# Weight turning and scale rows moved to the front of TensorE's order, second softmax moved among the state-space quarters

## What was changed

The products that make the scale rows and the turning of the integer weights stand first on TensorE, with their copies on ScalarE before the first softmax; the eight diagonals get a buffer each, inside rows not yet written. The convolution is done in two pairs around the second quarter's products, its rows and the second softmax stand between the sines, exponentials and operands of the third and fourth quarter, and VectorE reads the convolution's maxima before the third operands. VectorE's copies of the state-space rows come last, behind the statistics of component 4.

```diff
         selT = sb("selT", [P, B, L])
         wi = [sb(f"wi{n}", [P, IT, L], BF16) for n in range(4)]
         wnat = [hs[:, n * IT:(n + 1) * IT] for n in range(4)]
-        diag = sb("diag", [P, 2, P])
+        diag = hs[:, TILES - 4:TILES - 2].rearrange("p a (n t) -> p a n t", t=P)
 
         ldt = sb("ldt", [P, 2, H_SSM])
         lam = sb("lam", [P, 2])
...
-        ctmp = diag[:].rearrange("p a h -> p (a h)")
...
-        s_conv, s_xcT = sem("conv_rows_ready"), sem("conv_transposed")
+        s_cv, s_conv, s_xcT = sem("conv_products"), sem("conv_rows_ready"), sem("conv_transposed")
...
             ssm_sines(1)
             ssm_exps(0)
             ssm_exps(1)
+            def conv_rows(b):
+                act.wait_ge(s_cv, b + 1)
+                act.activation(hs[:, b * COMPS + 3], ps[b][:], ACT.Identity, bias=convb[:]).then_inc(s_conv, 1)
+
+            def soft_rows(k, b):
+                act.wait_ge(s_tp, (2 + 2 * k) * B + b + 1)
+                act.copy(hs[:, b * COMPS + 2 * (k + 1)], ps[4 * k + b][:]).then_inc(s_ev, 1)
+
+            def turned_shares(k, b):
+                act.wait_ge(s_tp, (1 + 2 * k) * B + b + 1)
+                act.copy(selT[:, b], ps[4 + b][:]).then_inc(s_ev, 1)
+
             for n in range(4):
                 weight_ints(n)
+            for n in range(2):
+                act.wait_ge(s_swr, IT * (n + 1))
+                act.copy(swrow[:, n], ps[6 + n][:]).then_inc(s_swe, 1)
+            for n in range(4):
+                for i in range(IT):
+                    m = n * IT + i
+                    act.wait_ge(s_wtp, m + 1)
+                    act.copy(wTq[n][:, i], ps[m % 4][:].bitcast(BF16)[:, 0:L]).then_inc(s_wev, 1)
             softmax(0, lambda t: emb[:, t])
             for b in range(B):
                 act.wait_ge(s_tp, b + 1)
                 act.copy(xT[:, b, 2:], ps[b][:]).then_inc(s_ev, 1)
             ssm_copies(0)
             softmax_shares(0)
+            conv_rows(0)
+            conv_rows(1)
+            ssm_sines(2)
             ssm_copies(1)
             for b in range(B):
-                act.wait_ge(s_tp, B + b + 1)
-                act.copy(selT[:, b], ps[4 + b][:]).then_inc(s_ev, 1)
-            ssm_sines(2)
+                turned_shares(0, b)
+            ssm_exps(2)
+            conv_rows(2)
+            conv_rows(3)
             ssm_sines(3)
-            ssm_exps(2)
             ssm_exps(3)
-            for n in range(4):
-                for i in range(IT):
-                    m = n * IT + i
-                    act.wait_ge(s_wtp, m + 1)
-                    act.copy(wTq[n][:, i], ps[m % 4][:].bitcast(BF16)[:, 0:L]).then_inc(s_wev, 1)
+            softmax(1, lambda t: ps[4 + t // TT][:, (t % TT) * P:(t % TT + 1) * P])
             for b in range(B):
-                act.wait_ge(s_tp, 2 * B + b + 1)
-                act.copy(hs[:, b * COMPS + 2], ps[4 + b][:]).then_inc(s_ev, 1)
+                soft_rows(0, b)
+            softmax_shares(1)
+            ssm_copies(2)
             for b in range(B):
-                act.wait_ge(s_tp, 3 * B + b + 1)
-                act.activation(hs[:, b * COMPS + 3], ps[b][:], ACT.Identity, bias=convb[:]).then_inc(s_conv, 1)
-            softmax(1, lambda t: ps[4 + t // TT][:, (t % TT) * P:(t % TT + 1) * P])
-            ssm_copies(2)
+                turned_shares(1, b)
+            soft_rows(1, 0)
+            soft_rows(1, 1)
             ssm_copies(3)
-            softmax_shares(1)
-            for b in range(B):
-                act.wait_ge(s_tp, 4 * B + b + 1)
-                act.copy(selT[:, b], ps[4 + b][:]).then_inc(s_ev, 1)
-            for b in range(B):
-                act.wait_ge(s_tp, 5 * B + b + 1)
-                act.copy(hs[:, b * COMPS + 4], ps[b][:]).then_inc(s_ev, 1)
-            for n in range(2):
-                act.wait_ge(s_swr, IT * (n + 1))
-                act.copy(swrow[:, n], ps[4 + n][:]).then_inc(s_swe, 1)
+            soft_rows(1, 2)
+            soft_rows(1, 3)
 
         @block.tensor
         def _(pe):
...
                     mm = pe.matmul(out, A[:, h], X0[:, h, 0:STEPS_J], start=True, stop=True)
                 mm.then_inc(s_kmm, 1)
 
+            def conv(b):
+                pe.wait_ge(s_ev, b + 1)
+                for k in range(3):
+                    mm = pe.matmul(ps[b][:], convw[:, k], xT[:, b, k:k + L], start=k == 0, stop=k == 2)
+                mm.then_inc(s_cv, 1)
+
+            def turn_shares(b):
+                for t in range(TT):
+                    mm = pe.transpose(ps[4 + b][:, t * P:(t + 1) * P], sel[:, b * TT + t], ident[:])
+                mm.then_inc(s_tp, 1)
+
             pe.wait_ge(s_const, 96)
+            pe.wait_ge(s_ones, 2)
+            for m in range(2 * IT):
+                pe.wait_ge(s_diag, m + 1)
+                pe.matmul(ps[6 + m // IT][:, (m % IT) * P:(m % IT + 1) * P], ones[:], diag[:, m // IT, m % IT],
+                          start=True, stop=True).then_inc(s_swr, 1)
+            for n in range(4):
+                pe.wait_ge(s_wint, n + 1)
+                for i in range(IT):
+                    m = n * IT + i
+                    if m >= 4:
+                        pe.wait_ge(s_wev, m - 3)
+                    for o in range(IT):
+                        mm = pe.transpose(ps[m % 4][:].bitcast(BF16)[:, o * P:(o + 1) * P],
+                                          wi[n][:, o, i * P:(i + 1) * P], identb[:])
+                    mm.then_inc(s_wtp, 1)
             ssm_products(0)
             for b in range(B):
                 pe.wait_ge(s_x, b + 1)
+                pe.wait_ge(s_wev, 16 - 3 + b)
                 for t in range(TT):
                     mm = pe.transpose(ps[b][:, t * P:(t + 1) * P], emb[:, b * TT + t], ident[:])
                 mm.then_inc(s_tp, 1)
+            conv(0)
+            conv(1)
+            pe.wait_ge(s_swe, 2)
             ssm_products(1)
             for b in range(B):
                 pe.wait_ge(s_sel, TT * (b + 1))
                 if b % 2 == 0:
                     pe.wait_ge(s_kev, 2 + b)
-                for t in range(TT):
-                    mm = pe.transpose(ps[4 + b][:, t * P:(t + 1) * P], sel[:, b * TT + t], ident[:])
-                mm.then_inc(s_tp, 1)
-
-            pe.wait_ge(s_ones, 2)
-            for n in range(4):
-                pe.wait_ge(s_wint, n + 1)
-                for i in range(IT):
-                    m = n * IT + i
-                    if m < 4:
-                        pe.wait_ge(s_ev, m + 1)
-                    else:
-                        pe.wait_ge(s_wev, m - 3)
-                    for o in range(IT):
-                        mm = pe.transpose(ps[m % 4][:].bitcast(BF16)[:, o * P:(o + 1) * P],
-                                          wi[n][:, o, i * P:(i + 1) * P], identb[:])
-                    mm.then_inc(s_wtp, 1)
-
-            for b in range(B):
-                pe.wait_ge(s_ev, B + b + 1)
-                pe.matmul(ps[4 + b][:], spos[:, 0], selT[:, b], start=True, stop=True).then_inc(s_tp, 1)
-
-            for b in range(B):
-                pe.wait_ge(s_wev, 16 - 3 + b)
-                for k in range(3):
-                    mm = pe.matmul(ps[b][:], convw[:, k], xT[:, b, k:k + L], start=k == 0, stop=k == 2)
-                mm.then_inc(s_tp, 1)
+                turn_shares(b)
+            conv(2)
+            conv(3)
             for b in range(B):
                 pe.wait_ge(s_conv, b + 1)
-                pe.wait_ge(s_ev, 2 * B + b + 1)
+                pe.wait_ge(s_ev, B + b + 1)
                 for t in range(TT):
                     mm = pe.transpose(ps[4 + b][:, t * P:(t + 1) * P], hs[:, b * COMPS + 3, t * P:(t + 1) * P], ident[:])
                 mm.then_inc(s_xcT, 1)
+            for b in range(B):
+                pe.matmul(ps[b][:], spos[:, 0], selT[:, b], start=True, stop=True).then_inc(s_tp, 1)
+            pe.wait_ge(s_ev, 2 * B + 2)
             ssm_products(2)
-            ssm_products(3)
             for b in range(B):
                 pe.wait_ge(s_sel, NT + TT * (b + 1))
-                for t in range(TT):
-                    mm = pe.transpose(ps[4 + b][:, t * P:(t + 1) * P], sel[:, b * TT + t], ident[:])
-                mm.then_inc(s_tp, 1)
-            for b in range(B):
+                turn_shares(b)
+
+            def soft(b):
                 pe.wait_ge(s_ev, 3 * B + b + 1)
-                if b % 2 == 0:
-                    pe.wait_ge(s_kev, 6 + b)
-                pe.matmul(ps[b][:], spos[:, 1], selT[:, b], start=True, stop=True).then_inc(s_tp, 1)
-
-            pe.wait_ge(s_ev, 4 * B)
-            for m in range(2 * IT):
-                pe.wait_ge(s_diag, m + 1)
-                pe.matmul(ps[4 + m // IT][:, (m % IT) * P:(m % IT + 1) * P], ones[:], diag[:, m % 2],
-                          start=True, stop=True).then_inc(s_swr, 1)
+                pe.matmul(ps[4 + b][:], spos[:, 1], selT[:, b], start=True, stop=True).then_inc(s_tp, 1)
+
+            soft(0)
+            soft(1)
+            pe.wait_ge(s_ev, 3 * B)
```

(37 more changed lines are left out.)

## The program it belongs to

```python
K = jnp.einsum('chn,hnl->chl', Wc, jnp.exp(P)).real       # component 0: state-space kernel
x = emb_table[sequences] * sqrt(128) + positional_encoding
x = jnp.transpose(x, (0, 2, 1))                           # component 1
xc = conv_general_dilated(x_pad, conv_w) + conv_b         # component 3, three taps

def softpos_axis1(x, spos):
    sel = jax.nn.softmax(x[:, :n_subpos, :], axis=1)
    return concatenate([x, einsum('bjt,jk->bkt', sel, spos)], axis=1)
y0 = softpos_axis1(x, spos0)                              # its second half: component 2
y1 = softpos_axis1(xc, spos1)                             # its second half: component 4

def _quant_weight(w):                                     # for q, k, v and o
    s = max(abs(w), axis=-1) / Q_MAX
    return clip(round(w / s)) * s
...
h = h + attention(_layernorm(h)); h = h + mixture_of_experts(_layernorm(h))
```

## Where the time went without the edit

| what | us |
|---|---|
| median of three runs | 1580.78 |
| profiled execution, its own time | 1577.52 |
| span of its trace | 1575.7 |
| VectorE busy, whole span | 1186.9 (75%) |
| TensorE matmul busy, whole span | 1240.8 (79%) |
| ScalarE busy, whole span | 859.7 (55%) |
| end of the row stage's last instruction | 167.06 |

### Profiler output for the unedited kernel

One profiled execution on the slowest core, in us unless ns is written; L12 is line 12 of the kernel. 1 busy time (PEld: TensorE's weight loads), 2 busy tenths in 40 slices (PEclk: granted clock), 3 DMA queues, 4 the chain that ended last, 5 costly groups with the idle time before them and its releaser, 6 DMA issues. The chain is left out here.

```text
span 1575.7 us, 30172 instructions
## 1 busy us (share of the span) xinstructions
PE 1240.8 (79%) x10197; PEld 721.0 (46%) x10318; DVE 1186.9 (75%) x2043; ACT 859.7 (55%) x1832; POOL 368.5 (23%) x229
## 2 busy tenths in 40 slices
PE   0249438738999999999999988546449999999997
PEld 0245314312434444444444333134347777777775
DVE  7985899978878888888888878669865555555553
ACT  3676374522767677777777667864114443444432
POOL 4000110021333333333331012010022233222321
PEclk9959668966999999999999999858669999999999
DMA  5000305997567677776665674375359999999982
GB/s 169 0 0 1 118 1 178 302 240 187 160 171 197 198 199 196 202 199 190 190 163 127 113 171 130 89 135 164 137 190 354 309 304 312 316 310 313 303 280 34
DMA packets 115038, 289.68 MB, mean 184 GB/s; under 512 B 19943, under 2 KB 54759, under 8 KB 104613
## 3 DMA queue, kind: packets, MB, share of 16 engines
q1 hardware_dynamic: 90300, 207.46, 43.4%
q0 software_dynamic: 23712, 81.28, 19.2%
q10 hardware_dynamic: 960, 0.17, 0.1%
HBM read 203.60 MB, written 85.08 MB: 183 GB/s over the span
## 5 line engine op out<-in xcount | busy, mean ns | idle before, releaser
L1519 ACT ACTIVATE pT<-p 128x512 f32<-128x512 f32 x800 | 422.1, 607 | 177.7 <-PE p L1409 101.8
L1481 DVE TENSOR_REDUCE mxa<-p 128x1 f32<-128x512 f32 x640 | 409.2, 682 | 101.2 <-PE p L1391 100.6
L1391 PE MATMUL p<-ks,qs 96*128 96x512 bf16 x640 | 254.3, 400 | 34.5 <-DMA vs<-d_v 24.1
L1409 PE MATMUL p<-qs,ks 128*128 128x512 bf16 x560 | 215.7, 385 | 29.3 <-DMA qs<-nmT 17.3
L1427 PE MATMUL p<-pT,vs 128*32 128x128 f32 (+1 forms) x2560 | 206.6, 440 | 1.4 <-ACT pT L1519 1.4
L2199 PE MATMUL p<-x,w 128*128 128x256 bf16 (+1 forms) x1728 | 145.5, 246 | 0.0
L2199 PEld LDWEIGHTS p<-x,w 128*128 128x128 bf16 x1728 | 133.5, 98 | 13.8
L1427 PEld LDWEIGHTS p<-pT,vs 128*32 128x32 f32 x2560 | 66.9, 109 | 153.6 <-issue 108.5
L2169 POOL DMA_INDIRECT out<-yo,slot_row x47 | 74.6, 1587 | 267.3 <-DVE yo L2312 255.9
L1391 PEld LDWEIGHTS p<-ks,qs 96*128 96x128 bf16 x640 | 62.3, 97 | 138.4 <-DVE mxa L1481 49.6
L1359 POOL CAST xT<-xT 128x2048 bf16<-128x2048 f32 x24 | 45.4, 1890 | 299.2 <-PE p L1427 287.3
(11 more groups left out here) (421 smaller groups left out, 1981.1 us busy)
## 6 DMA issues: line engine op xcount, KB each, us to landing
w<-d_w SPq DMA_DIRECT2D x18, 2048.0 KB, 9.5
d_w<-xT POOLq DMA_DIRECT2D x24, 1024.0 KB, 6.4
shared<-d_w SPq DMA_DIRECT2D x10, 2048.0 KB, 7.7
w<-d_w SPq DMA_DIRECT2D x18, 1024.0 KB, 10.3
xT<-in_w1T POOLq DMA_DIRECT2D x16, 1024.0 KB, 10.6
qs<-d_q SPq DMA_DIRECT2D x192, 80.0 KB, 3.6
ks<-d_k SPq DMA_DIRECT2D x192, 80.0 KB, 3.8
d_v<-xT SPq DMA_DIRECT2D x20, 512.0 KB, 4.6
```

The lines of the kernel that those rows point to most:

```text
L1391: mm = pe.matmul(out, qs[u][0:STACK, h, q], ks[u][0:STACK, h, 0:512], start=True, stop=True)
L1409: mm = pe.matmul(out, ks[u][:, h, k], qs[u][:, h, 0:512], start=True, stop=True)
L1481: dve.tensor_reduce(mxa[u][:, h, qt:qt + 1], bank, AX.X, ALU.max, negate=True).then_inc(s_mfree, 1)
L1519: act.activation(dst, ps[:, second_bank(c, s)], ACT.Exp).then_inc(s_p, 1)
```

## Timing with the edit

Change in run time: -1.5%.

The changed kernel took 1558.76 us (median of four runs, 1557.2 to 1562.96) against 1581.62 us before (four runs, 1579.75 to 1584.54). The ratio is 0.985, 95% interval 0.9825 to 0.9876: 1.5% faster. The traced execution took 1557.2 us, its span is 1555.4 us.

The account below looks back on a forecast made before the run. VectorE bounds the row stage, and the kernel follows; of 24 us of waits, 23 us go (stage end near 144 us), less 5 us for a low TensorE clock: 18 us saved, 1562.5 us, range 1556 to 1570.

Parts of the forecast that it names:

- The bound: Row stage: VectorE is the busiest engine and its waits behind 104 us, 24 us, are what can be won.
- The prediction's other side: Row stage: TensorE at low clock throughout and its strict order string engines together again; with 2 us of diagonals, 1586 us.
- The name of the wait: VectorE behind 104 us: waits 11.04 us until the second softmax is through and TensorE reaches the diagonals.
- The diagonals: VectorE between 20 and 104 us: eight scale-row products' diagonals, now early, delay it about 2 us.
- The weight copies: ScalarE ahead of the first softmax: 7.89 us of weight copies fit into its 14.43 us wait.
- The mis-sized term: First two convolutions: half-speed TensorE costs about 5 us more, turned rows hold VectorE 2 to 8 us; 5 us off gain.
- Switching tables: ScalarE in the row stage: changes between sines and exponentials once more each way, in slack.

## Afterwards

### Why the prediction was right

**The bound.** The prediction took VectorE as what sets the row stage's length, and its waits, some 24 us, as all that can be won. That held. VectorE's waits behind 100 us fell from 25.3 to 2.6 us, and the stage ended 23.6 us earlier (143.48 instead of 167.06 us). The kernel's median fell by 22.9 us, from 1581.62 to 1558.76 us. The prediction's other side, that the engines' strict orders string together again and give 1586 us, didn't come: one wait of 2.63 us is what is left of that.

**The main cause.** In the old order the second softmax's exponentials began when VectorE had only 7.2 us of statistics left to do beside them:

```profile
136.76 7.21 DVE L654 BATCH_NORM_STATS2 bst<-hs 128x6 f32<-128x512 f32 x12
136.87 0.37 ACT L363 ACTIVATE sel<-p,negmax 128x128 f32<-128x128 f32 x1 [2.27 <-DVE negmax L648]
```

So VectorE waited out the rest of its chain, shares, turns, products and copies, for 11.04 us. The change makes that chain run beside the operands of the third and fourth quarter (exponentials from 112.43 us). With the softmax alone put back behind the last operands the stage ended 12.8 us later, 1.4 us of that from a later start of the execution, and two waits, 4.2 and 9.7 us, stood on VectorE again. The softmax can only run there if its input, the turned convolution rows, is ready by about 107 us. Two other parts of the change see to that: with the weight turning put back before the convolution, and all four convolutions behind it, VectorE waited 13.2 us for these rows and the stage ended 14.9 us later; with the sines and exponentials grouped again it waited 4.5 us for them and ended 5.2 us later, 0.6 us of that from a later start. Without the later starts the three costs add up to 31 us, more than the 23.6 us gained, so they aren't shares of it: the parts depend on one another. Scale rows and weight turning moved to the front of the old order alone gained 7.5 us of stage (ratio 0.9955, 0.9934 to 0.9976). The last two undone parts rest on one execution each.

**The name of the wait.** VectorE's longest wait, 11.04 us, was listed under the scale-row product. The prediction read it as the second softmax's chain, with the scale rows only its last link. With only the scale rows and the weight turning moved to the front, this was confirmed: the scale rows were gone from the end, and 11.28 us of waiting stood under the next product in TensorE's order.

**The diagonals.** The prediction counted eight of them, made early, as a delay of 2 us; they took 1.63 us, where VectorE had no idle time. It names only the delay: the old order paid 1.92 us for the same eight at its end, so their move cost nothing.

**The weight copies.** That ScalarE's 7.9 us of them fit into its 14.43 us wait ahead of the first softmax held: 7.23 us of that wait were left.

**The mis-sized term.** The prediction's sum had the fourth operands end near 129 us and the stage near 144 us; 127.68 and 143.48 us were measured. It then took 5 us off the gain for a low TensorE clock at the first two convolutions, which would make VectorE wait 2 to 8 us for the turned rows. That cost didn't come: their 12 matmuls took 5.42 us (0.45 us each; before the change 24 took 10.47 us, 0.44 each), and the granted clock was 1.00 between 83 and 90 us, after TensorE had been busy with products and turns from 71.8 to 81.7 us. The second two did run slower, 7.02 us in a stretch at 0.79, after TensorE had stood 3.42 us without work ahead of the eight turns before them; but the rows were turned by 106.63 us, and VectorE went from its copies to the maxima at 107.00 us without a wait. Without the 5 us the forecast would have been 1580.78 - 23 = 1557.8 us; that it comes so near the 1558.76 us measured is partly luck, since attention alone differs by up to 11 us between traced executions. The low clock cost more elsewhere: after 9.06 us without work TensorE made the third quarter's products in 7.04 us at a granted clock of 0.50, and the fourth's, 64 matmuls of the same shape, in 3.92 us at 1.00. The 0.50 and 1.00 are the engine's two levels, 1.2 and 2.4 GHz. That is 3.1 us more, on a chain at whose end VectorE waits 2.63 us; whether a warm engine would win those back wasn't tried.

**Switching tables.** Each change between sines and exponentials makes ScalarE load a table. The prediction put the extra changes in slack. That held: the trace shows two more table loads of 1.28 us in the stretch (four between 91 and 111 us, two before the change), and VectorE waits for no exponential; grouping the two kinds again, which saves both loads, made the stage end 5.2 us later (4.7 us without the later start). The Trainium skill, page "ScalarE: Activation LUTs", section "Table sets: the hidden batching unit", advises to batch calls by set. Here the measurement decides the other way: the order in which the results are needed counts for more than the loads.

The Trainium skill, page "Perfetto Trace Analysis", section "Optimization Strategy", says that where the most-contended engine changes over time, interleaving the stretches can help. The trace agrees: the softmax chain, limited by ScalarE and TensorE, now runs beside operands that keep VectorE busy, and VectorE's waits fell by 22.7 us.

**What stays open.** The part of the row copies' new place at the very end, the split of the front placing between scale rows and weight turning, and the part of the convolution's two pairs weren't measured alone. Attention took 594.8 to 606.0 us in the traced executions of six kernels whose attention is the same; what sets that wasn't looked into.

### What to carry to other kernels

A long wait is named after the last link of a chain; ask what the chain waited for first, since moving the named instruction alone leaves the wait under another name (11.04 us, then 11.28 us). Where one engine bounds a stage, start each side chain early enough to run beside that engine's longest block, and put work that only fills other engines (here 7.9 us of weight copies) into a wait that nothing downstream needs. Such moves can depend on one another: test them by undoing one at a time in the finished order, since what a part gains alone in the old order (here 7.5 us for scale rows and weight turning together) doesn't tell what taking it out of the new one costs (14.9 us for the weight turning put back ahead of the convolution).

### What the runs showed of the hardware

- A table load took 1.28 us and the exponential behind it began 0.01 us after its end (load at 98.77 us, exponential at 100.06 us). The Trainium skill, page "ScalarE: Activation LUTs", section "What ACT_TABLE_LOAD costs", gives 1.28 us for the load as well, and 2.66 us for a switch with its drain; no gap for a drain shows here, nor ahead of the load (the copies before it ended at 96.73 + 2.02 = 98.75 us).
- Sixty-four small products of one shape took 7.04 us at a granted clock of 0.50 and 3.92 us at 1.00, a ratio of 1.8, within 16 us of one execution (119.13 to 134.88 us).
